# Query and key projections in the score banks, and two copies ahead of each early exponential, in a wide cross-attention

**Profiler page.** How to read it: one execution, slowest core, us unless ns; L and a number is a source line. 1 busy time by engine, 2 the same in 40 slices (tenths; PEclk the granted TensorE clock), 3 DMA queues, 4 the chain that set the end, 5 groups by cost and what they waited for, 6 DMA issues and landing times.

```text
span 980.0 us, 21056 instructions
## 1 busy us (share of the span) xinstructions
PE 763.4 (78%) x7069; PEld 622.6 (64%) x7069; DVE 574.6 (59%) x1586; ACT 511.0 (52%) x1341; POOL 412.7 (42%) x603
## 2 busy tenths in 40 slices
PE   4656999999999678899928778999898872079950
PEld 3544677777777464399914467888888860079940
DVE  3865566677665361356536748667777754036545
ACT  2434577776666245377714435556655533046642
POOL 3245354555553317645522204343333334754533
PEclk9976899999999758999967989999999975579975
DMA  6205000000000036841130010111110151141131
GB/s 183 56 0 213 1 2 2 3 1 3 1 2 2 1 107 225 290 116 34 36 97 1 1 52 26 49 50 48 48 46 26 47 154 45 54 118 44 37 96 58
DMA packets 47010, 58.16 MB, mean 59 GB/s; under 512 B 5014, under 2 KB 37356, under 8 KB 46668
## 3 DMA queue, kind: packets, MB, share of 16 engines
q1 hardware_dynamic: 41516, 42.22, 14.1%
q0 software_dynamic: 4544, 9.38, 3.0%
q10 hardware_dynamic: 864, 5.45, 1.3%
HBM read 33.04 MB, written 24.00 MB: 58 GB/s over the span
## 4 chain that ended last, share of the span: by engine, by line
PE 60%; DVE 13%; issue 8%; DMA 8%; POOL 6%; ACT 4%; SPq 1%; DVEq 0%; POOLq 0%; ACTq 0%
PE bank L1716 7%; PE bank L1726 7%; PE bank L807 5%; PE bank L795 5%; PE bank L844 3%; PE bank L1343 3%; POOL slots_in L1897 3%; DMA ctx_rows<-in_ctx 3%; PE bank L1377 3%; PE bank L1672 3%; PE bank L1360 2%; PE bank L1329 2%; PE bank L791 2%; PE bank L882 1%; DVE probs L1486 1%
## 5 line engine op out<-in xcount | busy, mean ns | idle before, releaser
L979 POOL TENSOR_SCALAR_AFFINE_SELECT probs<-probs 128x512 f32<-128x512 f32 x128 | 79.6, 635 | 103.0 <-ACT probs L894 102.5
L1460 POOL TENSOR_TENSOR probs<-probs,den 128x512 f32<-128x512 f32 x64 | 65.7, 1039 | 127.1 <-DVE den L1497 127.1
L1910 POOL DMA_INDIRECT slots_out<-tile_y,tile_rows x78 | 78.0, 1000 | 84.9 <-DVE tile_y L2115 82.0
L1021 DVE TENSOR_REDUCE peakw<-bank 128x4 f32<-128x512 f32 x128 | 82.4, 685 | 50.9 <-PE bank L795 50.6
L1867 ACT ACTIVATE hidden<-bank,w 128x128 f32<-128x128 f32 x312 | 89.1, 369 | 40.3 <-DVE w L2109 38.0
L894 ACT ACTIVATE probs<-bank 128x512 f32<-128x512 f32 x128 | 73.0, 597 | 71.1 <-PE bank L807 71.1
L1716 PE MATMUL bank<-tileT,w 128*128 128x128 f32 x624 | 85.3, 281 | 0.6 <-ACT tileT L1859 0.6
L1726 PE MATMUL bank<-w,hidden 128*128 128x128 f32 x624 | 83.4, 278 | 0.0
L1897 POOL DMA_INDIRECT slots_in<-m_rows,slot x64 | 61.9, 966 | 50.9 <-DVE slot L2057 32.0
L1716 PEld LDWEIGHTS bank<-tileT,w 128*128 128x128 f32 x624 | 78.3, 197 | 2.3 <-ACT tileT L1859 1.2
L2102 DVE COPY w<-experts 128x512 f32 x78 | 34.5, 443 | 75.7 <-PE bank L1716 49.5
(11 more groups left out here) (340 smaller groups left out, 1840.2 us busy)
## 6 DMA issues: line engine op xcount, KB each, us to landing
v_ahead<-v_keep SPq DMA_DIRECT2D x16, 512.0 KB, 3.1
v_wide<-v_ahead SPq DMA_DIRECT2D x16, 512.0 KB, 3.6
slots_in<-spare ACTq DMA_DIRECT2D x2, 2535.0 KB, 11.3
tile_rows<-slots_in SPq DMA_DIRECT2D x8, 520.0 KB
w_rows<-in_L_ffn_fc_w SPq DMA_DIRECT2D x16, 256.0 KB, 3.3
pairs<-slots_out SPq DMA_DIRECT2D x16, 256.0 KB, 3.3
experts<-in_L_ffn_W SPq DMA_DIRECT2D x16, 256.0 KB, 5.4
slots_out<-tile_y,tile_rows POOLq DMA_INDIRECT x78
```

The lines of the kernel that those rows point to most:

```text
L979: nc.gpsimd.affine_select(out=pr, in_=pr, compare_op=ALU.is_ge, fill=0.0, base=0, pattern=[[0, HG], [1, P]], channel_multiplier=-1).then_i ...
L1021: nc.vector.tensor_reduce(spread[:, :, g, 0:2], quarters(g % 2).rearrange("p (v j) k -> p v j k", v=2), AX.X, ALU.max).then_inc(NS["peaks" ...
L1460: nc.gpsimd.tensor_tensor(probs[p1][:, hs, :], probs[p1][:, hs, :], den[p1][:, hs].unsqueeze(2).to_broadcast([P, HG, P]), ALU.mult).then_i ...
L1910: nc.gpsimd.indirect_dma_start(slots_out[s.layer], bass.IndirectOffsetOnAxis(tile_rows[:, t, P:P + 1].bitcast(U32), 0), tile_y[t % SEND][: ...
```

**Timings so far.**

| what | before |
|---|---|
| median of 3 runs | 985.57 us |
| the profiled execution, its time / its span | 981.69 / 980.0 us |
| granted TensorE clock, mean | 0.887 |
| busy share PE / DVE / ACT / POOL | 78% / 59% / 52% / 42% |
| score products L1316, first to last start | 581.8 to 779.2 us |
| chain that ended last, lines of the wide attention | L1343 3%, L1377 3%, L1360 2%, L1329 2%, L1486 1% |
| L1360 projections, x_q / x_k | 37.7 / 34.7 us busy |
| L1400 copies of turned probabilities | 34.6 us busy, 594 ns each |
| L1393 exponentials | 39.9 us busy, 626 ns each; idle before 58.7 us, for L1486 |

**Computes.**

```python
DIM, H, DH, INNER = 128, 16, 64, 1024
SCALE = DH ** (-0.5)
q = (x @ Wq).reshape(B, L, H, DH).transpose(0, 2, 1, 3)
k = (context @ Wk).reshape(B, R, H, DH).transpose(0, 2, 1, 3)
v = (context @ Wv).reshape(B, R, H, DH).transpose(0, 2, 1, 3)
scores = jnp.einsum('bhld,bhrd->bhlr', q, k) * SCALE
attn = jax.nn.softmax(scores, axis=-1)
out = jnp.einsum('bhlr,bhrd->bhld', attn, v).reshape(B, L, INNER) @ Wo
# x = x + out, where the x inside is the layernorm of the running x
```

**Change tried.** The projections of block i+2 are written to banks 0 to 3, one group each, and no longer to banks 4 and 5. They wait there until VectorE has shifted the scores of block i+1 out of the bank. In return the score products drop their wait on `shifted`, and the first two groups of transposes drop theirs on `through`. ScalarE reads the projections from the new banks, and its order at the start of an iteration becomes copy, copy, exponential, copy, copy, exponential, where it was exponential, copy, copy, exponential, copy, copy.

```diff
--- before.py
+++ after.py
@@ -1307,8 +1307,6 @@
                     b = i + 1
                     for half in range(2):
                         pe.wait_ge(W["through"], G * b + 2 * half + 2)
-                        if later(b, 1):
-                            pe.wait_ge(W["shifted"], G * (b - 1) + 2 * half + 2)
                         for j in range(HG):
                             c = HG * half + j
                             for odd in range(2):
@@ -1323,8 +1321,6 @@
                         pe.wait_ge(W["clean"], G * b + g + 1)
                         if g >= 2:
                             pe.wait_ge(W["probsT"], G * b + g - 1)
-                        elif not isinstance(b, int) or b + 1 < NB:
-                            pe.wait_ge(W["through"], G * (b + 1) + g + 3)
                         for j in range(HG):
                             mm = nc.tensor.transpose(quarters(4 + g % 2)[:, j, :], probs[p0][:, HG * g + j, :], ident[:, :])
                         mm.then_inc(W["turn_ps"], 1)
@@ -1349,15 +1345,11 @@
                     b = i + 2
                     pe.wait_ge(W["both"], b + 1)
                     for g in range(G):
-                        if g >= 2:
-                            pe.wait_ge(W["through"], G * b + g - 1)
-                        elif there(i):
-                            pe.wait_ge(W["probsT"], G * i + g + 3)
-                        elif b >= 1:
-                            pe.wait_ge(W["through"], G * (b - 1) + g + 3)
+                        if later(b, 1):
+                            pe.wait_ge(W["shifted"], G * (b - 1) + g + 1)
                         for j in range(HG):
                             c = HG * (g // 2) + j
-                            mm = nc.tensor.matmul(quarters(4 + g % 2)[:, j, :], (x1_q, x1_k)[g % 2][:, c, :],
+                            mm = nc.tensor.matmul(quarters(g)[:, j, :], (x1_q, x1_k)[g % 2][:, c, :],
                                                   bothT[p0][:, g % 2, :], start=True, stop=True)
                         mm.then_inc(W["through_ps"], 1)
                 if there(i + 3):
@@ -1407,15 +1399,15 @@
                         if g == 0 and later(b, 2):
                             act.wait_ge(W["score_ps"], G * (b - 1))
                         first = WB * (g % 2) + HG * (g // 2)
-                        nc.scalar.activation(wide[p0][:, first:first + HG, :], quarters(4 + g % 2),
+                        nc.scalar.activation(wide[p0][:, first:first + HG, :], quarters(g),
                                              ACT.Copy).then_inc(W["through"], 1)
 
-                exps(0)
                 turned_probs(0)
                 turned_probs(1)
-                exps(1)
+                exps(0)
                 turned_probs(2)
                 turned_probs(3)
+                exps(1)
                 if there(i):
                     for half in range(2):
                         act.wait_ge(W["av_ps"], 2 * i + half + 1)
```

**Effect.** Run time went down by 0.7%.

| what | before | after |
|---|---|---|
| median, device time | 983.82 us (11 runs, 981.51 to 987.63) | 976.05 us (11 runs, 973.98 to 981.55) |
| ratio | | 0.993, 95% interval 0.9908 to 0.9952 |
| span of the profiled execution | 980.0 us | 976.4 us |
| start of the first / last score product | 581.8 / 779.2 us | 586.1 / 776.3 us |
| that stretch, "the stage" below | 197.4 us | 190.2 us |

A forecast was written before the change was run, and what follows sets the result against it. TensorE, nearly never idle in a middle block, was taken to set the pace. Gaining 0.68 us and losing 0.17 left 0.5 us a block; sixteen blocks gave 8 us off 985.57, so 977.5 us, range 971 to 983.

The forecast's parts named there:

- the 0.93 us hole of TensorE in each block: Middle block, inside the transposes: TensorE idles 0.93 us before the third group, awaiting ScalarE's copy; 12.3 us over 13 blocks.
- how much the third transpose group would move: Transposes of a middle block: the third group starts near 647.72 instead of 648.40, as the copies move up 0.68 us.
- the estimate that the first turned group can be copied 0.6 us after the transposes start: Start of the transposes: the first turned group is readable about 0.6 us after they start, at 647.0.
- some 0.15 us of signalling: Value products, second half: wanted near 649.78, they start near 649.95, after the fourth copy's end near 649.8 plus signalling.
- 0.17 us would be given back: Value products, second half: waiting for ScalarE's fourth copy behind an exponential loses 0.17 us of the 0.68.
- the sum of 0.5 us a block: Each block: the 0.68 us gained at the transposes, less 0.17 us lost at the value products, leaves 0.5 us.
- sixteen blocks give 8 us: Whole stage: sixteen blocks at 0.5 us each take 8 us off 985.57 us.
- the move to the score banks costs little: Projections: starting at 650.85, fourth group 2.7 us later, they hardly wait, since the last score group is shifted at 651.34.
- VectorE, GpSimd and the later exponentials follow TensorE and keep their slack: Other engines' work in the block: it moves along with TensorE and does not become limiting; no size given.
- The case for a slower kernel: Projections wait 0.7 us a block, overdrawing the gain by 0.2 us; 3 us over the stage, 989 us; slower 0.04.

**Why the prediction was right, and where two of its terms were wrong.**

The main cause of the measured gain: TensorE waited in every block with its third group of transposes until ScalarE had copied the first group out of the same bank, and ScalarE took an exponential first. With the copies first, the third group started 0.51 us earlier in a middle block (1.51 instead of 2.02 us after the first), and the stage, from the first to the last score product, fell from 197.4 to 190.2 us. With ScalarE's new order alone the stage took 190.5 us and the kernel 976.03 us, against 976.05 us with the full change. With the projections moved to the score banks and ScalarE's old order the stage took 197.9 us and the kernel 985.4 us, against 983.82 us before.

- Where the time would come from: the 0.93 us hole of TensorE in each block. Right. Over the stage TensorE gained 7.9 us there, and no other stretch of it changed by more than 0.7 us.
- By how much the third transpose group would move: 0.68 us was forecast, 0.51 us measured. The step that failed is the estimate that the first turned group can be copied 0.6 us after the transposes start. The copy began 0.77 us after it. For the value products the sum allowed some 0.15 us of signalling on top, but not here.
- That 0.17 us would be given back because the value products wait for the fourth copy: wrong, nothing was given back. From their start to the first projection it was 1.90 us before, after, and with all four copies moved ahead of both exponentials. In a middle block of the changed kernel the fourth copy ended at 639.53 us. The second half of the products starts, by an estimate, at about 639.7 us (half of 1.90 us after their start at 638.73), so the copy was just in time.
- These two errors are of the same size, 0.17 us, and of opposite sign, which is why the sum of 0.5 us a block was met. That is luck: the median distance from one block's scores to the next fell from 13.37 to 12.86 us.
- That sixteen blocks give 8 us: 7.2 us were measured in the stage. Between the scores of 16 blocks lie 15 distances, and the first holds no transposes of probabilities (9.0 us in both kernels). The 14 others at 0.51 us give 7.1 us.
- That the move to the score banks costs little: right. Its new wait for the shifted scores adds up to 1.1 us, mostly at the start of the stage, and it does away with 1.1 us of TensorE's wait for the copies of projections.
- That VectorE, GpSimd and the later exponentials follow TensorE and keep their slack: right for the outcome. The forecast left out a load. TensorE's transposes of the inputs wait for the context rows, and their load is issued only after the value products. On the page of the kernel before, this load is 3% of the chain that ended last (`DMA ctx_rows<-in_ctx 3%`). Load and reader both follow the value products, so what moves these moves both, and the wait stays. With this load issued earlier, on top of the change, the stage took 181.3 us and the kernel 967.92 us. The 0.7 us that the changed kernel lost between the projections and the next scores lie at this wait, but the kernel with only the projections moved lost 0.6 us there as well, so their cause is open.
- The case for a slower kernel, 0.7 us a block of waiting for shifted banks, did not come about: in a middle block of the changed kernel the last shift starts at 640.44 us and takes 0.69 us, and the fourth projection group, the one that needs it, starts at 643.41 us.

The forecast time of 977.5 us stands against 976.05 us measured, inside the range of 971 to 983 us. It was counted from 985.57 us, the median of 3 runs. From the later median of 983.82 us the same 8 us would give 975.8 us.

**What to carry to other kernels.**

When an engine off the critical path has several inputs to serve, put first the one that frees a buffer for the bottleneck engine, and leave until later what only feeds slack: two lines put later were worth 7 us, and moving another user of the same banks elsewhere nothing. To size such a swap, count from the start of the producer to the start of the consumer in existing rows (here 0.77 us for a group of four transposes), since that includes completion and signalling. When you add up what a wait costs, take distances from start to start too, and count in how many blocks the wait occurs. Look also at the order in one issue queue: a load that could go out early is late if it stands behind one that must wait.

**What the runs showed of the hardware.**

SyncE issued its loads in the order of the program, also where a later one was free to go. The program lets a context load go once the inputs of the block two before are turned and the context load before it has landed, and both are done an iteration earlier. Yet in each of the 13 blocks from 600 to 760 us of the changed kernel it went out 0.7 to 1.1 us behind the value load that waits for the value products (641.96 us behind 640.95 us in one), and took a median of 3.0 us to land (1.7 to 3.8). The Trainium skill, "DMA: Bandwidth & Descriptors", section "Anatomy of one DMA — SWDGE (gpsimd) path", says that the engines which move the data do not wait on semaphores, and that the sequencer which issues the transfer does. That section is on loads issued by GpSimd, and these are issued by SyncE. The trace agrees for them: with the context load ahead in the same queue, 8.9 us of the stage went.

A gap that repeats in each block need not be cured with more buffers. The Trainium skill, "Perfetto Trace Analysis", section "Optimization Strategy", says that such consistent bubbles can mean too little SBUF or PSUM for the next tile. The trace agrees in that the third group of transposes is written to the bank of the first and waits until it has been read. But of the 0.93 us, 0.51 went by copying that bank out sooner, and taking the projections out of the two banks changed nothing (15.3 us idle in both kernels). Whether banks of their own for the third and fourth group would remove the other 0.42 us was not tried. The kernel uses all eight banks.

The time at which the same code ahead of the stage ends varied more than the change is worth. The first score product started between 580.9 and 589.7 us in six profiled executions. The windows view (busy us of each engine, with the granted clock as a share of full speed after POOL) for 100 to 200 us, before and after:

```profile
100.00:200.00 100.00, 98.58 (x1247) 72.66 (x1249) 65.16 (x164) 71.90 (x186) 47.90 (x90) 0.97 0.01 2
```
```profile
100.00:200.00 100.00, 98.75 (x1204) 73.57 (x1204) 62.22 (x157) 68.88 (x178) 46.08 (x86) 0.91 0.01 2
```

A mean of 0.91 instead of 0.97 means that TensorE spent more of this stretch at 1.2 GHz, the lower of its two levels. It shows 1204 products there instead of 1247 with the same busy time, in code that is the same in both kernels. The other engines got less far as well (VectorE 157 instructions instead of 164, ScalarE 178 instead of 186), and the kernel came to the stage 4.3 us later. In the stage itself the granted clock was 1.00 in both, which is why the stage measures this change better than the span does. What lowered the clock in some executions is open.
